# Second attention: DVE does a slot's event ahead of the copy of the turned head in place of behind it

## The chip, the cores and the metric

The kernel runs on one core of a Trainium2 chip. The core has five engines that take their instructions in order, each from its own queue: PE (matmuls and transposes, results to PSUM), DVE (vector work), ACT (activations), POOL (elementwise work) and SP (which issues DMAs). They meet at semaphores. The metric is the device time of the whole program in microseconds, the median of several runs; lower is better.

## The reference

Two layers are computed, each an attention with a residual behind it and then a mixture of experts. x is 4 chunks (the batch) of 512 tokens of width 128. The change lies in the second layer's attention:

```
q = (x @ Wq + bq).reshape(B, N, 16, 8)
k = (y @ Wk + bk).reshape(B, M, 16, 8)
v = (y @ Wv + bv).reshape(B, M, 16, 8)
scores = einsum('bnhd,bmhd->bhnm', q, k) / sqrt(8)
attn = softmax(scores, axis=-1)
out = einsum('bhnm,bmhd->bnhd', attn, v).reshape(B, N, 128)
h = relu(out @ W1 + b1)
return h @ W2 + b2
```

N is 512 and M is 154. Its result is added to x. The mixture behind it takes the layer norm of that sum as its router's input: it needs the transposed, normalised tokens and eight logits for each.

## The kernel before

The second attention runs from about 450 to 627 us of the profiled span, between the two mixtures. It has four bodies, one for each chunk b, and a body has 16 slots (g,i), written out in order: four groups g of four heads i. Every engine's program has the same slots; within a slot each engine does its part of head (g,i) or of an older one.

What happens to a head: PE makes its scores (L1948, four matmuls of 128x154 into one of two pairs of PSUM banks). DVE scans them for the negated row maximum (`scan`, L1801, two instructions). ACT takes the exponentials and their sums (L1722, four of them). DVE takes the reciprocal of the sums one slot later (`recip`, L1806), and POOL multiplies by it (`norm_head`, L1595 and L1596). One group later PE turns the head (`turn_head`, L1961, four transposes into one of two banks, `turn`), and in the next slot DVE copies it to SBUF (`turn_out`, L1812, `probs_t`). The last 26 of the 154 columns of four heads are gathered in `rests`, which PE turns behind head 3 as a fifth item (`probs_rt`). Another group later PE mixes: `mix_heads` (L1975) waits for the copies of a group's four heads, `mix_rests` (L1982) for that of its rests.

PE's `turn_head` waits until the copy before last is done, since two banks alternate (`turned1_out`).

Beside the heads each slot carries at most one or two "events", by a table (`layer1_slots`): matmuls that use one PSUM bank, `work1`, in turn. An event of slot (g,i) is the last thing that PE does in that slot; ACT and DVE take its result out during the next slot. Each event waits on PE until the one before it has left the bank (`work1_free`). Those with work on DVE are:
- Q3 in (0,0), and Q0, Q1, Q2 in (3,0), (3,1), (3,2): the queries of a quarter of the heads, three matmuls (L503 to L505). ACT writes them as the high half (L1671), behind the first two exponentials of its slot; DVE, which waits for that (`split1_hi`), writes the low half (L1773, `q`). Q0 to Q2 are for the next body, and the last body has none.
- W2 in (1,3): the feed-forward's second product (L1922). DVE adds it to x (L1778) and takes the layer norm's statistics (`out_first`, L712 to L717). At the end of slot (2,1) DVE normalises (`out_second`, L724, `xn_out`), with POOL's power of -1/2 (`rstd`) in between.
- XN in (2,2): the transposed normalised tokens (L1926), which ACT writes as a high half (L1695) and DVE as a low half (L1786, `xt_blo`).
- LT in (2,3): the router's logits, three matmuls (L503 to L505 with `gate_hi` and `gate_lo`), which DVE copies out (L1790, `gate_rows`).
- LTT in (3,3): the logits turned back (L1931), which DVE copies out (L1794).

W2, XN, LT and LTT of a body belong to the chunk before, so the first body (b = 0) has none of them; the last chunk's come behind the bodies.

In DVE's program a slot is: scan; reciprocal of the head before; the copies in `turns` (the head that PE turned in the slot before, and the rests behind head 3); the events in `waiting`. The copies are of the group before, so the first group of body 0 has none. Behind the last body DVE's `main` does what the last slot left over in the same order.

Of the kernel before, what the change touches and what calls it, by code (L numbers as in the profile page):

```python
# [160 lines left out]
def program(nc, a, out):  # L161
# [8 lines left out]
    with stack:  # L170
# [299 lines left out]
        def tokens(b):  # L470
            return x_tok[:, bass.ds(NT * b, NT), :]
# [20 lines left out]
        def settled(eng):  # L492

            eng.wait_ge(x_loaded, 16)
# [212 lines left out]
        def layernorm(dve, xn, r, ready):  # L707

            def first(b):
                x = tile_of(b)  # L710
                for t in range(NT):
                    at = vec.mark(nc.vector.bn_stats(stats[:, t, :], x(t)))  # L712
                hold(dve, vec.sem, at)
                for t in range(NT):
                    at = vec.mark(nc.vector.bn_aggr(moments[:, t, :], stats[:, t, :]))
                dve.wait_ge(vec.sem, at)
                nc.vector.tensor_scalar(r[:], moments[:, :, 1], EPS, None, ALU.add).then_inc(var_ready, 1)  # L717

            def second(b, n):
                x = tile_of(b)  # L720
                settled(dve)
                dve.wait_ge(rstd_ready, n)
                for t in range(NT):
                    last = nc.vector.tensor_scalar(xn[:, t, :], x(t), moments[:, t, 0:1], r[:, t:t + 1],  # L724
                                                   ALU.subtract, ALU.mult)
                last.then_inc(ready, 1)
            return first, second
# [1028 lines left out]
        def attention1_vector(dve):  # L1756
            out_first, out_second = layernorm(dve, xn_out, rstd_out, xn1_ready)
            def weights():
                dve.wait_ge(l1_loaded, L1_LOADS)
                nc.vector.tensor_scalar(bk_col, bk_col, DH1 ** -0.5, None, ALU.mult).then_inc(bk_scaled, 1)  # L1760
                dve.wait_ge(wq1_hi, 2)
                nc.vector.tensor_tensor(wq1[1][:], wq1_raw, wq1[0][:].bitcast(F32), ALU.subtract)
                nc.vector.tensor_tensor(gate1[1][:], gate1_raw, gate1[0][:].bitcast(F32), ALU.subtract).then_inc(wq1_lo, 1)

            def use(event, b, uses, before):

                n, kind = uses[event], event[0]
                held = first1[n - 1] if uses is FIRST_USES1 else work1
                if kind == "Q":
                    i = int(event[1])  # L1770

                    dve.wait_ge(split1_hi, split1_before(event, b, uses))
                    nc.vector.scalar_tensor_tensor(q1[64:P, i, :], held[64:P, :], bq_col[64:P, i:i + 1],  # L1773
                                                   q1[64:P, i, :].bitcast(F32), ALU.add, ALU.subtract).then_inc(work1_free, 1)
                elif event == "W2":
                    settled(dve)
                    dve.wait_ge(work1_ready, before + n)
                    nc.vector.tensor_tensor(tokens(b - 1), work1.rearrange("p (t d) -> p t d", t=NT), tokens(b - 1), ALU.add)\  # L1778
                        .then_inc(work1_free, 1)
                    settled(dve)  # L1780
                    dve.wait_ge(work1_free, before + n)
                    out_first(b - 1)
                elif event == "XN":
                    settled(dve)
                    dve.wait_ge(split1_hi, split1_before(event, b, uses))
                    nc.vector.tensor_tensor(row(xt_b[1], b - 1), work1, row(xt_b[0], b - 1).bitcast(F32), ALU.subtract)\  # L1786
                        .then_inc(work1_free, 1)
                elif event == "LT":
                    dve.wait_ge(work1_ready, before + n)
                    nc.vector.tensor_copy(gate_rows[:], work1).then_inc(work1_free, 1)  # L1790
                elif event == "LTT":
                    settled(dve)
                    dve.wait_ge(work1_ready, before + n)
                    nc.vector.tensor_copy(logits[:, bass.ds(NT * (b - 1), NT), :],  # L1794
                                          work1.rearrange("p (t e) -> p t e", t=NT)[:, :, 0:E1]).then_inc(work1_free, 1)

            def scan(b, g, i):
                for half in range(2):
                    t = slice(2 * half, 2 * half + 2)
                    dve.wait_ge(scores1_ready, 32 * b + (8 * g + 2 * i + half + 1))  # L1800
                    nc.vector.tensor_reduce(neg_max[g % 2][:, i, t], scores[i % 2][:, t, 0:CTX], AX.X, ALU.max, negate=True)\  # L1801
                        .then_inc(scores1_scanned, 1)

            def recip(b, g, i):
                dve.wait_ge(probs1_ready, 32 * b + (8 * g + 2 * i + 2))
                nc.vector.reciprocal(rden[g % 2][:, i, :], den[g % 2][:, i, :]).then_inc(recip1_ready, 1)  # L1806

            def turn_out(b, g, i):
                u = 5 * (g % 4) + i
                dve.wait_ge(turned1, 20 * b + (5 * g + i + 1))  # L1810
                dst = probs1_t[:, i, :] if i < GH else probs1_rt[:]
                nc.vector.tensor_copy(dst, turn[u % 2]).then_inc(turned1_out, 1)  # L1812

            def first():
                for event in LAYER1_FIRST:
                    use(event, 0, FIRST_USES1, 0)

            def body(b, post, nxt):
                begins = isinstance(b, int) and b == 0
                slots, uses, before = layer1_slots(post, nxt), USES1[post, nxt], uses1_before(b)  # L1820
                vec.begin(base[0] if begins else base[0] + (b - 1) * LN_MARKS)
                waiting, turns = carried
                for g in range(GROUPS):
                    for i in range(GH):
                        begun = not (begins and g == 0)
                        scan(b, g, i)
                        if i:
                            recip(b, g, i - 1)
                        elif begun:
                            recip(b, g - 1, GH - 1)  # L1830
                        for args in turns:
                            turn_out(*args)
                        for args in waiting:
                            use(*args)
                        waiting = [(event, b, uses, before) for event in slots[g, i]]
                        turns = [(b, g - 1, i)] * begun + [(b, g - 1, GH)] * (begun and i == GH - 1)
                        if post and (g, i) == (2, 1):
                            out_second(b - 1, b + 3 * BATCH)
                        if not post:
                            xa_ends[0]((g, i))  # L1840
                carried[:] = [waiting, turns]

            base, xa_ends, carried = [], [], [[], []]

            def main(xa_end):
                xa_ends.append(xa_end)
                base.append(vec.base + vec.n)
                chunks_flat(body)
                waiting, turns = carried
                for args in turns:  # L1850
                    turn_out(*args)
                for args in waiting:
                    use(*args)
                vec.begin(base[0] + LN_MARKS * (BATCH - 1))
                recip(BATCH - 1, GROUPS - 1, GH - 1)
                for i in range(GH + 1):
                    turn_out(BATCH - 1, GROUPS - 1, i)

            def end(event):
                if event == "LN":  # L1860
                    out_second(BATCH - 1, 4 * BATCH)
                else:
                    use(event, BATCH, END_USES1, uses1_before(BATCH))
            return weights, first, main, end

        def split1_before(event, b, uses):

            if uses is FIRST_USES1:
                return int(event[1]) + 1

            if uses is END_USES1:
                return 4 * BATCH + (BATCH - 1) + 1
            post = uses is not USES1[0, 1]
            within = {"Q3": 1, "XN": 2, "Q0": 2 + post, "Q1": 3 + post, "Q2": 4 + post}[event]
            if not post:
                return 3 + within
            return (b - 1) * 5 + (3 + 4 + within)
# [700 lines left out]
```

## Time and profile before

| | us |
|---|---|
| median of 3 runs (844.64 to 849.56) | 847.92 |
| the profiled execution, its time | 848.83 |
| the same, its span from first to last instruction | 847.0 |
| PE busy | 766.1 (90% of the span) |
| DVE busy | 601.0 (71%) |
| ACT busy | 538.6 (64%) |
| POOL busy | 456.7 (54%) |

Busy shares are means over four stages with different limits. A row of the timeline gives the start, the length, the engine, the line of the kernel, what is written from what, and in brackets the idle time just before it with what ended it. A matmul's length reaches to its modelled end, so the next one may start before it is over. ACT and DVE also show the end of one instruction overlapping the start of the next by a little.

### The profile page before, as it was taken

The numbers are of one execution on the slowest core, as the hardware profiler recorded it, in microseconds if no ns is written. First come the engines' busy times: TensorE is split into PE (matmuls) and PEld (weight loads), VectorE is DVE, ScalarE is ACT, GpSimd is POOL, SyncE is SP. The second block draws the span as 40 slices with busy tenths as digits, with TensorE's granted clock in tenths as the row PEclk, the third lists the DMA queues.
The fourth block names the chain that finished last, engine by engine and source line by source line (L and its number), as shares of the span: only waits on it lengthen the run. The fifth ranks groups of instructions, "written<-read, shape, count | busy, mean of one in ns | idle before, by whom it ended". The sixth has DMA issues, their size and how long they took to land.

```text
span 847.0 us, 13566 instructions
## 1 busy us (share of the span) xinstructions
PE 766.1 (90%) x4169; PEld 572.3 (68%) x4169; DVE 601.0 (71%) x1444; ACT 538.6 (64%) x1656; POOL 456.7 (54%) x556
## 2 busy tenths in 40 slices
PE   8998999898997988999996978788888999999997
PEld 7786676676674766777776656555556676768785
DVE  2566757758665774868767878778757995888785
ACT  1356655646643564555557886767658886778885
POOL 0335534454443674666677875665447543556464
PEclk9779999999999999999996899999999999999999
DMA  9500000200000215333250000000000002222120
GB/s 212 194 1 1 1 2 1 99 3 1 3 1 2 76 51 163 111 115 121 95 206 1 1 1 2 1 2 1 1 0 1 1 1 85 68 63 74 61 74 28
DMA packets 18785, 40.80 MB, mean 48 GB/s; under 512 B 2656, under 2 KB 9056, under 8 KB 18336
## 3 DMA queue, kind: packets, MB, share of 16 engines
q1 hardware_dynamic: 16688, 36.81, 13.3%
q10 hardware_dynamic: 2032, 3.20, 1.6%
q8 instruction: 31, 0.51, 0.3%
q14 instruction: 34, 0.28, 0.1%
HBM read 38.76 MB, written 1.25 MB: 47 GB/s over the span
## 4 chain that ended last, share of the span: by engine, by line
PE 49%; DVE 23%; ACT 10%; POOL 8%; issue 8%; DMA 1%; POOLq 0%; SPq 0%; DVEq 0%; ACTq 0%
POOL h_lo L1435 7%; PE psum L503 5%; PE psum L505 5%; PE psum L504 5%; ACT probs L1722 4%; PE psum L1070 4%; PE psum L1107 3%; PE psum L2154 2%; PE psum L1160 2%; PE psum L1086 2%; PE psum L2156 2%; PE psum L2155 2%; PE psum L1961 2%; PE psum L1078 2%; DVE neg_max L1801 2%
## 5 line engine op out<-in xcount | busy, mean ns | idle before, releaser
L1722 ACT ACTIVATE probs<-psum,neg_max 128x154 f32<-128x154 f32 x256 | 96.9, 400 | 36.1 <-DVE neg_max L1801 36.0
L1435 POOL TENSOR_TENSOR h_lo<-h,h_hi 128x512 fp32r<-128x512 f32 x68 | 87.8, 1292 | 50.8 <-ACT h_hi L1378 50.6
L680 ACT ACTIVATE probs<-psum,neg_max 128x150 f32<-128x150 f32 x256 | 95.1, 391 | 26.4 <-DVE neg_max L815 26.4
L2294 POOL TENSOR_TENSOR h_lo<-h,h_hi 128x512 fp32r<-128x512 f32 x40 | 54.1, 1353 | 57.2 <-ACT h_hi L2243 57.0
L553 POOL TENSOR_TENSOR rests<-probs,rden 128x88 f32<-128x88 f32 x64 | 21.5, 336 | 97.1 <-DVE rden L843 97.0
L2392 DVE TENSOR_TENSOR h<-psum,shares 128x512 f32<-128x512 f32 x80 | 54.0, 686 | 19.5 <-ACT psum L2233 18.3
L555 POOL TENSOR_TENSOR probs<-probs,rden 128x512 f32<-128x512 f32 x64 | 66.7, 1043 | 0.0
L1596 POOL TENSOR_TENSOR probs<-probs,rden 128x512 f32<-128x512 f32 x64 | 66.7, 1043 | 0.0
L1400 ACT ACTIVATE psum<-psum 128x512 f32<-128x512 f32 x64 | 37.2, 582 | 41.8 <-PE psum L505 41.3
L1801 DVE TENSOR_REDUCE neg_max<-psum 128x2 f32<-128x308 f32 x128 | 54.9, 471 | 12.5 <-PE psum L1948 12.2
L815 DVE TENSOR_REDUCE neg_max<-psum 128x2 f32<-128x300 f32 x128 | 54.5, 463 | 11.8 <-PE psum L505 9.4
L849 DVE COPY probs_t<-psum 128x512 f32<-128x512 f32 x64 | 43.1, 674 | 26.0 <-PE psum L1160 26.0
L1503 DVE TENSOR_TENSOR gated<-psum,shares 128x512 f32<-128x512 f32 x64 | 44.0, 688 | 24.3 <-ACT psum L1400 24.1
L503 PE MATMUL psum<-xt_bhi,w_both 128*128 (+1 forms) x136 | 56.4, 414 | 3.9 <-ACT psum L1400 2.2
L2233 ACT ACTIVATE psum<-psum,b_cols 128x512 f32<-128x512 f32 x80 | 52.6, 659 | 11.0 <-PE psum L505 9.6
L1378 ACT ACTIVATE h_hi<-h 128x512 fp32r<-128x512 f32 x68 | 42.5, 625 | 25.9 <-DVE h L1508 22.6
L2154 PE MATMUL psum<-h_hi,w2s_hi 128*128 128x512 f32 x128 | 52.4, 409 | 6.2 <-DVE h_lo L2294 3.3
L2243 ACT ACTIVATE h_hi<-h 128x512 fp32r<-128x512 f32 x80 | 49.9, 625 | 10.8 <-DVE h L2392 10.7
L1948 PE MATMUL psum<-keys,q 128*128 128x154 f32 x256 | 48.2, 310 | 7.8 <-ACT probs L1722 7.1
L1722 ACT ACTIVATION_READ_ACCUMULATOR probs<-psum,neg_max 128x1 f32 x256 | 55.3, 216 | 0.0
L504 PE MATMUL psum<-xt_blo,w_both 128*128 (+1 forms) x136 | 54.6, 401 | 0.0
L1508 DVE TENSOR_TENSOR h<-gated,psum 128x512 f32<-128x512 f32 x68 | 46.8, 688 | 10.9 <-POOL h_lo L1435 5.6
(262 smaller groups left out, 2296.1 us busy)
## 6 DMA issues: line engine op xcount, KB each, us to landing
shares<-share_dram SPq DMA_DIRECT2D x32, 512.0 KB, 3.7
shares<-share_dram SPq DMA_DIRECT2D x20, 256.0 KB, 3.5
raw<-in_w SPq DMA_DIRECT2D x2, 2048.0 KB, 11.1
raw<-in_w SPq DMA_DIRECT2D x1, 3264.0 KB, 12.9
share_first<-share_dram SPq DMA_DIRECT2D x8, 256.0 KB, 3.2
x_tok<-in_x SPq DMA_DIRECT2D x4, 256.0 KB, 15.2
act<-share_dram SPq DMA_DIRECT2D x4, 256.0 KB, 3.7
out<-x_tok SPq DMA_DIRECT2D x4, 256.0 KB, 3.1
```

What stands on the lines that cost most here:

```text
L503: nc.tensor.matmul(dst, w[0], x[0], start=True, stop=False)
L504: nc.tensor.matmul(dst, w[0], x[1], start=False, stop=False)
L555: nc.gpsimd.tensor_tensor(rows[:, :, 0:MAIN], rows[:, :, 0:MAIN], r.to_broadcast([P, NT, MAIN]), ALU.mult)\
L680: last = nc.scalar.activation(probs[g % 2][:, head, t, :], scores0[t][:, h, :], ACT.Exp, bias=neg_max[g % 2][:, head, t:t + 1], accum_out= ...
L815: nc.vector.tensor_reduce(neg_max[g % 2][:, pair, t], scores0[t], AX.X, ALU.max, negate=True)\
L1435: nc.gpsimd.tensor_tensor(h0_lo[e % SPLITS][:], h0[e % 2][:], h0_hi[e % SPLITS][:].bitcast(F32), ALU.subtract)\
L1596: nc.gpsimd.tensor_tensor(rows[:, :, 0:MAIN], rows[:, :, 0:MAIN], r.to_broadcast([P, NT, MAIN]), ALU.mult)\
L1722: last = nc.scalar.activation(probs1[g % 2][:, i, t, :], scores[i % 2][:, t, 0:CTX], ACT.Exp, bias=neg_max[g % 2][:, i, t:t + 1], accum_ou ...
L1801: nc.vector.tensor_reduce(neg_max[g % 2][:, i, t], scores[i % 2][:, t, 0:CTX], AX.X, ALU.max, negate=True)\
L2154: nc.tensor.matmul(dst, w[0], h, start=start, stop=False)
L2294: engine.tensor_tensor(h1_lo[u % 4][:], src[u % 4][:], h1_hi[u % 4][:].bitcast(F32), ALU.subtract)\
L2392: nc.vector.tensor_tensor(h1[u % 4][:], act1_held[u % 2], shares1[:, e % RING1, :], ALU.mult).then_inc(h1_done, 1)
```

## The change

In DVE's slot, and in the part behind the last body, the two loops change places: the events in `waiting` come first, then the copies in `turns`. No instruction is added or taken away, and no other engine's program changes.

```diff
@@ attention1_vector, body @@
                         elif begun:
                             recip(b, g - 1, GH - 1)
+                        for args in waiting:
+                            use(*args)
                         for args in turns:
                             turn_out(*args)
-                        for args in waiting:
-                            use(*args)
@@ attention1_vector, main @@
                 waiting, turns = carried
+                for args in waiting:
+                    use(*args)
                 for args in turns:
                     turn_out(*args)
-                for args in waiting:
-                    use(*args)
```

The first place is DVE's slot (3,1) of body 0, the first in which both an event and a copy are due: a scan (`neg_max`), a reciprocal (`rden`), the copy of head (2,0) and Q0's low half, then the next scan. Before:

```order
L1801 TENSOR_REDUCE neg_max<-psum 128x2 x2
L1806 RECIPROCAL rden<-den 128x4
L1812 COPY probs_t<-psum 128x512
L1773 SCALAR_TENSOR_TENSOR q<-psum,cols,q 64x512
L1801 TENSOR_REDUCE neg_max<-psum 128x2 x2
```

After:

```order
L1801 TENSOR_REDUCE neg_max<-psum 128x2 x2
L1806 RECIPROCAL rden<-den 128x4
L1773 SCALAR_TENSOR_TENSOR q<-psum,cols,q 64x512
L1812 COPY probs_t<-psum 128x512
L1801 TENSOR_REDUCE neg_max<-psum 128x2 x2
```

The copy has moved from ahead of Q0's low half to behind it. All the other Q slots read the same way.

The second place is DVE's slots (1,3) to (2,1) of body 1, where W2's event is (`x_tok` down to `rstd_out`, the statistics), with the copies of head (0,3) and of group 0's rests. Before:

```order
L1801 TENSOR_REDUCE neg_max<-psum 128x2 x2
L1806 RECIPROCAL rden<-den 128x4
L1812 COPY probs_t<-psum 128x512
L1812 COPY probs_rt<-psum 128x512
L1778 TENSOR_TENSOR x_tok<-psum,x_tok 128x512
L712 BN_STATS stats<-x_tok 128x6 x4
L499 MEMSET scrap 128x1
L715 BN_AGGR moments<-stats 128x2 x4
L717 TENSOR_SCALAR rstd_out<-moments 128x4
L1801 TENSOR_REDUCE neg_max<-psum 128x2 x2
```

After:

```order
L1801 TENSOR_REDUCE neg_max<-psum 128x2 x2
L1806 RECIPROCAL rden<-den 128x4
L1778 TENSOR_TENSOR x_tok<-psum,x_tok 128x512
L712 BN_STATS stats<-x_tok 128x6 x4
L499 MEMSET scrap 128x1
L715 BN_AGGR moments<-stats 128x2 x4
L717 TENSOR_SCALAR rstd_out<-moments 128x4
L1812 COPY probs_t<-psum 128x512
L1812 COPY probs_rt<-psum 128x512
L1801 TENSOR_REDUCE neg_max<-psum 128x2 x2
```

Both copies have moved from ahead of W2's five steps to behind them, directly ahead of the scan of (2,1).

The third place is DVE's slots (2,3) and (3,0) of body 1, with XN (`xt_blo`) and LT (`gate_rows`). Before:

```order
L1801 TENSOR_REDUCE neg_max<-psum 128x2 x2
L1806 RECIPROCAL rden<-den 128x4
L1812 COPY probs_t<-psum 128x512
L1786 TENSOR_TENSOR xt_blo<-psum,xt_bhi 128x512
L1801 TENSOR_REDUCE neg_max<-psum 128x2 x2
L1806 RECIPROCAL rden<-den 128x4
L1812 COPY probs_t<-psum 128x512
L1812 COPY probs_rt<-psum 128x512
L1790 COPY gate_rows<-psum 128x512
L1801 TENSOR_REDUCE neg_max<-psum 128x2 x2
```

After:

```order
L1801 TENSOR_REDUCE neg_max<-psum 128x2 x2
L1806 RECIPROCAL rden<-den 128x4
L1786 TENSOR_TENSOR xt_blo<-psum,xt_bhi 128x512
L1812 COPY probs_t<-psum 128x512
L1801 TENSOR_REDUCE neg_max<-psum 128x2 x2
L1806 RECIPROCAL rden<-den 128x4
L1790 COPY gate_rows<-psum 128x512
L1812 COPY probs_t<-psum 128x512
L1812 COPY probs_rt<-psum 128x512
L1801 TENSOR_REDUCE neg_max<-psum 128x2 x2
```

The copy of head (1,2) now stands behind XN's low half, and LT's copy out stands ahead of the copies of head (1,3) and of group 1's rests.

## Rows read from the trace of the kernel before

**Rows 1.** Windows: length, busy us of PE, PEld, DVE, ACT, POOL, clock, DMA.
```profile
450.00:627.00 177.00, 147.65 (x924) 104.40 (x925) 136.37 (x345) 126.81 (x577) 116.16 (x159) 0.91 0.00 1
...
520.00:522.00 2.00, 2.00 (x9) 1.65 (x8) 2.00 (x6) 1.53 (x9) 0.84 (x2) 0.56 0.01 4
```

**Rows 2.** Waits of the second attention, 450 to 627 us: total us, times, longest.
```profile
ACT probs L1722 <- DVE neg_max L1801: 36.0, 35, 2.9
...
DVE q L1773 <- ACT q L1671: 7.5, 13, 1.1
...
PE psum L503 <- DVE q L1773: 2.8, 3, 0.9
```

**Rows 3.** Timeline of slot (3,2), body 1: start us, length us, engine, line.
```profile
527.12 0.66 DVE L1812 COPY probs_t<-psum 128x512 f32<-128x512 f32 x1
...
527.39 0.69 ACT L1671 ACTIVATE q<-psum,cols 128x512 fp32r<-128x512 f32 x1
...
528.11 0.76 DVE L1773 SCALAR_TENSOR_TENSOR q<-psum,cols,q 64x512 fp32r<-64x512 f32 x1 [0.33 <-ACT q L1671]
...
528.90 0.86 DVE L1801 TENSOR_REDUCE neg_max<-psum 128x2 f32<-128x308 f32 x2
...
529.41 0.39 ACT L1722 ACTIVATE probs<-psum,neg_max 128x154 f32<-128x154 f32 x1 [0.59 <-DVE neg_max L1801]
```

**Rows 4.** Timeline where a body ends: after bodies 0, 1 and 3.
```profile
486.89 0.86 DVE L1801 TENSOR_REDUCE neg_max<-psum 128x2 f32<-128x308 f32 x2
...
530.60 0.66 PE L1961 MATMUL psum<-ident,rests 128*128 128x128 f32 x4 [0.25 <-DVE probs_t L1812]
...
530.87 0.76 DVE L1773 SCALAR_TENSOR_TENSOR q<-psum,cols,q 64x512 fp32r<-64x512 f32 x1 [0.33 <-ACT q L1671]
...
531.69 0.65 PE L1931 MATMUL psum<-ident,gate_rows 128*128 128x128 f32 x4 [0.43 <-DVE q L1773]
...
532.10 1.10 PE L1948 MATMUL psum<-keys,q 128*128 128x154 f32 x8
...
532.57 0.86 DVE L1801 TENSOR_REDUCE neg_max<-psum 128x2 f32<-128x308 f32 x2 [0.94 <-PE psum L1948]
...
534.73 0.18 DVE L1794 COPY logits<-psum 128x32 f32<-128x32 f32 x1
...
618.76 1.26 DVE L1812 COPY probs_t<-psum 128x512 f32<-128x512 f32 x2
...
620.50 1.07 PE L1975 MATMUL psum<-probs_t,v_main 128*32 128x512 f32 x8
```

**Rows 5.** Timeline of W2's slot (2,0) and the next, body 2.
```profile
556.28 0.69 DVE L1778 TENSOR_TENSOR x_tok<-psum,x_tok 128x512 f32<-128x512 f32 x1 [0.27 <-PE psum L1922]
...
558.48 0.85 DVE L1801 TENSOR_REDUCE neg_max<-psum 128x2 f32<-128x308 f32 x2
...
559.92 1.92 DVE L724 TENSOR_SCALAR xn_out<-x_tok,moments,rstd_out 128x128 f32<-128x128 f32 x4
559.95 1.04 POOL L1596 TENSOR_TENSOR probs<-probs,rden 128x512 f32<-128x512 f32 x1
...
561.76 0.85 DVE L1801 TENSOR_REDUCE neg_max<-psum 128x2 f32<-128x308 f32 x2
```

**Rows 6.** Timeline of XN and LT: body 1, and in body 2 the mixing.
```profile
519.53 0.69 DVE L1786 TENSOR_TENSOR xt_blo<-psum,xt_bhi 128x512 fp32r<-128x512 f32 x1 [0.48 <-ACT xt_bhi L1695]
...
520.27 0.79 PE L503 MATMUL psum<-xt_bhi,gate_hi 128*128 128x512 f32 x1
...
521.29 0.60 PE L505 MATMUL psum<-xt_bhi,gate_lo 128*128 128x512 f32 x1
...
522.24 1.07 PE L1975 MATMUL psum<-probs_t,v_main 128*32 128x512 f32 x8
...
522.76 0.85 DVE L1801 TENSOR_REDUCE neg_max<-psum 128x2 f32<-128x308 f32 x2
...
568.14 1.73 PE L1975 MATMUL psum<-probs_t,v_main 128*32 128x512 f32 x8
```

## The prediction

> **What bounds the kernel now.** I read the windows first, for the stretch of the second attention (about 450 to 627 us of the span). In its 177 us no engine is full: PE is busy 147.65 us, DVE 136.37, ACT 126.81 [rows 1]. A stage in which nothing is full is bound by a ring of waits, so the view of waits comes next. Its large entry that matters here is ACT: 35 times, 36.0 us in all, the exponentials wait for DVE's scan (the negated row maximum) [rows 2]. A scan that starts later is therefore, in most slots, an exponential that starts later. Third, the timeline of single slots, to see who holds up the scan.
>
> In a slot with a Q event [rows 3], DVE's copy of the turned head runs at 527.12. ACT writes its half of q at 527.39, after two exponentials of the same slot. DVE's half of q must wait for that and starts at 528.11; the next scan comes right behind it at 528.90, and ACT, which had been idle for 0.59 us, takes its next exponential at 529.41, half a microsecond into the scan. So the ring is scan, two exponentials, ACT's q, DVE's q, scan. The copy is beside it: it fills the time in which DVE waits for ACT, and 0.33 us of idle time are left behind it.
>
> **The change, part by part.** It adds and removes no instruction, and none of those that move issues a DMA. In eight of the 16 slots of a full body, DVE's event goes ahead of one or two copies. A copy of 128x512 takes 0.66 us [rows 3]; two in a row from 618.76 take 1.26 together [rows 4], so the next instruction starts 0.60 us after a copy, and 0.60 is what a copy costs the one behind it. The event cannot start sooner where it waits for ACT or PE anyway: 13 q events waited 7.5 us for ACT [rows 2], with the copy already out of the way. What the copy did in that gap it now does behind the event, ahead of the scan.
>
> *Q0, Q1, Q3.* Event at the same time, copy behind it, scan 0.60 us later, and ACT has no slack against the scan (0.59 us of idle time just before it) [rows 3]. Q0 and Q1 come in bodies 0, 1 and 2, Q3 with a copy in bodies 1, 2 and 3 (in body 0 no head has been turned yet, so nothing is swapped). That is 9 times 0.60, 5.4 us. The PE products behind these events are released by DVE's q, which does not move within the slot. Bounds: 0, if DVE found the event ready, to 0.66, the copy's whole duration.
>
> *Q2.* Here PE is pulled in. PE's turn of the group's rests waits for the copy of head 2 (two banks alternate, so it needs the copy before last); it started at 530.60 after a wait for that copy, and behind it in PE's queue stand LTT, at 531.69, released by q (530.87 to 531.63), and the next body's scores at 532.10, whose scan starts at 532.57 [rows 4]. After the change the copy runs from 531.66 to 532.32 and the turn starts at 532.37. Four transposes hold the next matmul off for 0.41 us (531.69 to 532.10): LTT at 532.78, the scores at 533.19, the scan at 533.66, 1.1 us later, in bodies 1 and 2. In body 0 there is no LTT and the scores were not waiting; the scan stood directly behind q at 486.89 [rows 4]. Now the copy ends at 487.55, the turn starts at 487.60, the scores at 488.01, and 0.47 later the scan, at 488.48: 1.6 us. Together 3.8 us.
>
> *LTT.* Its copy out takes 0.18 us [rows 4], some 0.1 until the next starts; it is ready, and goes ahead of two copies, of which the first releases the mixing matmuls. That is 0.1 us in two bodies. After the last body LTT waits for PE, which has it behind the turn of the rests: the mixing matmuls started at 620.50, right behind LTT, because the copy was long done [rows 4]; now they wait for LTT's copy and then the head's, 0.05 + 0.10 + 0.66 + 0.05, 0.9 us. Together 1.1 us.
>
> *W2.* This event is an addition to x and the statistics of the layer norm. It starts at 556.28, after 0.27 us of waiting for PE, with two copies in front of it that lay beside PE's W2; the scan behind it starts at 558.48 [rows 5]. The event stays where it is, and the two copies come behind it: 1.20 us. PE's mixing then waits for the first of them (done at 559.14), mixes for 1.07 us [rows 4] and turns head 0 (0.65, as LTT), so the copy of that head starts at about 560.9 and the normalising instructions at about 561.45, 1.5 us later than the 559.92 of before. But those four take 1.92 us and end where they do because POOL's multiply, 559.95 for 1.04 us, runs beside the first of them [rows 5]: from POOL's end at 560.99 to the next scan at 561.76 are 0.77 us. POOL's multiply goes by a reciprocal behind the scan, so it moves by at most 1.2 us and ends by 562.2, after the start at 561.45; from its end the 0.77 follow again. So the next scan is 1.0 to 1.2 us later; I take 1.1, with 1.5 as the upper bound. Three bodies: 3.3 us.
>
> The Trainium skill has a line on this: GPSIMD Engine Reference, section Specifications, says the SBUF interfaces are shared with VectorE, with contention for some forms of DVE instruction. The row agrees with it as far as one overlap can. Without any such sharing the three W2 slots would cost 4.5 us in place of 3.3.
>
> *XN and LT.* XN waits for ACT and starts at 519.53 as before. The copy that was ahead of it held a bank that PE's turn of the rests needs, and LT stands behind that turn on PE. Copy 520.13 to 520.79, turn from 520.84, LT's three matmuls from 521.25 in place of 520.27, so their end is at 522.87 in place of 521.89 [rows 6]. The scan of (3,0) is 0.60 us later meanwhile. LT's copy out, now ahead of two turned heads, waits for that end: 522.92, the copies at 523.52 and 524.12, the next scan at 524.72 in place of 522.76, and the mixing at 524.23 in place of 522.24 [rows 6]: 2.0 us. In body 2 the mixing ran from 568.14 for 1.73 us at a lower clock [rows 6], against 1.07 us elsewhere [rows 4]; by the same steps it would start some 1.65 us later, at 569.8, and end at 570.87 in place of 569.87, if the clock is up by then: 1.0 us. For the last body I take 1.5, between the two. Together 4.5 us; bounds 1.8 (three times the copy alone) and 6.
>
> **Sum:** 5.4 + 3.8 + 1.1 + 3.3 + 4.5 = 18.1 us. The profiled execution took 848.83 us (span 847.0), so 866.9; it was 0.9 above the median of 847.92, from which the same sum gives 866.0. I predict 866.5.
>
> Where does a stall go: ACT's wait for the scan grows, and PE's waits for copies (L1961 and L1975) become long. POOL has no part of its own. The mixture behind the stage starts with weights of the last mixing, so the delay is handed on.
>
> **The rivals.**
> *Only DVE's own shift counts.* If PE's turns and mixes find their copies in time after all, what is left is 12 Q slots and 3 XN at 0.60, W2 3.3 and LTT 0.2: 12.5 us, 861.3. For it: in a chain of several round trips a step can be lost to slack. Against it: PE already waits for exactly these copies at 530.60 [rows 4].
> *More time at the lower clock.* PE's granted clock was 0.56 of full speed between 520 and 522 us [rows 1], a mean of its two levels, 1.2 and 2.4 GHz. The change gives PE more waits. One mix loses 1.73 - 1.07 = 0.66 us; a drop over a slot with a mix and a product costs, as an estimate, twice that, 1.3. Two more in each of three bodies: 7.8 us, 874.7.
> *Not slower, by the bank that is single.* Events use one PSUM bank, turned heads two. If the event were ready when DVE gets to it, it would only trade places with the copy: the scan stays, and PE's next event starts up to 0.60 us earlier. PE waited 2.8 us for DVE's q ahead of products [rows 2]; all of it gone gives 848.83 - 2.8, 846.0. It decides as soon as ACT's q ends before DVE's reciprocal, at 527.12; it ended at 528.08 [rows 3]. The Trainium skill speaks for this side: Perfetto Trace Analysis, section Matmuls, says independent groups should rotate through banks, so that one is evacuated while the next is computed, and the single bank is the one that cannot. By that the bank that cannot rotate should be emptied first; the waits in front of q say that DVE cannot empty it earlier.
>
> **How the numbers follow.** My sum 0.65, DVE's shift alone 0.14, lower clock 0.13, not slower 0.08. The sum's own bounds (XN and LT at 1.8 or 6, W2 at 4.5) give 864 to 870. The range reaches to 859 below, to hold the second case, and to 873 above, for the nearer half of the clock case: some 0.85 of the whole. A measurement of this kernel can tell about 0.5% from no change, 843.7 to 852.2: slower 0.92, same 0.05, faster 0.03.
>
> **What would show it.** In the profile of the changed kernel, the Q slots of the timeline must read: reciprocal, idle time of about 1 us until ACT's q, q, copy, scan, at a pitch near 3.4 us instead of 2.8. The turn of the rests must wait behind q, and the three W2 slots must show the two copies between the statistics and the scan. PE's total wait for copies must grow by several us. DVE's busy time stays at 601. I am wrong if the scan follows DVE's q without the copy costing ACT anything, or if the three bodies lengthen by less than 3 us each.

## Result: 3.4% slower, and beyond the range

The changed kernel takes 876.95 us (872.86 to 879.0), the kernel before 847.72 in the same runs: a ratio of 1.0345, 95% interval 1.0309 to 1.0381. That is 29.2 us more, where the sum was 18.1. The sign was right; the time lies 4 us above the range.

The profiled execution of the changed kernel took 878.83 us, span 877.0 (before: 848.83 and 847.0). The mean granted clock fell from 0.961 to 0.938. From its page, the busy times:

```profile
PE 778.6 (89%) x4169; PEld 581.2 (66%) x4169; DVE 599.2 (68%) x1444; ACT 538.6 (61%) x1656; POOL 456.6 (52%) x556
```

DVE is as busy as before (601.0) and ACT too (538.6). PE executes the same 4169 matmuls and is busy 12.5 us longer (766.1 before). The same matmuls in more time point to a lower clock, and the sum had no term for that.

The view of waits of the changed kernel, over its second attention (engine and line, what it waited for, total us, times, longest), answers to [rows 2]:

```profile
POOL rests L1595 <- DVE rden L1806: 82.1, 46, 4.6
ACT probs L1722 <- DVE neg_max L1801: 56.7, 34, 4.1
DVE q L1773 <- ACT q L1671: 23.6, 13, 3.6
...
PE psum L1961 <- DVE probs_t L1812: 14.8, 10, 2.7
...
ACT q L1671 <- PE psum L505: 10.2, 6, 2.5
...
PE psum L1975 <- DVE probs_t L1812: 7.1, 12, 1.0
```

ACT's wait for the scan grew from 36.0 to 56.7 us, DVE's q for ACT from 7.5 to 23.6. PE's turns (L1961) waited 2.4 us for copies before and wait 14.8 now. The waits that the prediction named have grown. Two that it did not name grew as well. POOL, which is off the ring, waited 53.7 us for reciprocals before and waits 82.1 now. And ACT's half of q waits 10.2 us for the end of PE's product (L505), against 4.0 before. The kernel before, same view:

```profile
ACT q L1671 <- PE psum L505: 4.0, 6, 1.4
...
PE psum L1961 <- DVE probs_t L1812: 2.4, 7, 0.8
```

A product can end late because PE is slow or because PE was held up ahead of it. In e2 below, which has the changed order at the full clock, this wait is 3.4 us, so its growth here is the clock's.

A slot of the kind in [rows 3], from the timeline of the changed kernel, body 1, Q1 (start, length, engine and line, in brackets the idle time ahead and what ended it):

```profile
537.94 0.85 DVE L1801 TENSOR_REDUCE neg_max<-psum 128x2 f32<-128x308 f32 x2
...
538.82 0.18 DVE L1806 RECIPROCAL rden<-den 128x4 f32<-128x4 f32 x1
...
539.91 0.76 DVE L1773 SCALAR_TENSOR_TENSOR q<-psum,cols,q 64x512 fp32r<-64x512 f32 x1 [0.90 <-ACT q L1671]
...
540.70 0.69 DVE L1812 COPY probs_t<-psum 128x512 f32<-128x512 f32 x1
...
541.30 0.47 DVE L1801 TENSOR_REDUCE neg_max<-psum 128x2 f32<-128x308 f32 x1
```

Reciprocal, 0.90 us of idle time, q, copy, scan: from scan to scan 3.36 us. In the slot itself the prediction is met as it was written. The next slots, Q2 and the two behind it, go on like this:

```profile
544.06 0.69 DVE L1812 COPY probs_t<-psum 128x512 f32<-128x512 f32 x1
...
544.81 1.11 PE L1961 MATMUL psum<-ident,rests 128*128 128x128 f32 x4 [2.69 <-DVE probs_t L1812]
...
545.72 1.06 PE L1931 MATMUL psum<-ident,gate_rows 128*128 128x128 f32 x4
...
546.43 1.97 PE L1948 MATMUL psum<-keys,q 128*128 128x154 f32 x8
547.15 0.91 DVE L1801 TENSOR_REDUCE neg_max<-psum 128x2 f32<-128x308 f32 x2 [2.40 <-PE psum L1948]
...
549.00 1.94 PE L1975 MATMUL psum<-probs_t,v_main 128*32 128x512 f32 x8 [0.60 <-DVE probs_t L1812]
...
550.87 1.12 PE L1961 MATMUL psum<-ident,probs 128*128 128x128 f32 x4
...
551.63 0.78 PE L503 MATMUL psum<-xt_a_hi,wq_hi 128*128 128x512 f32 x1
...
553.89 0.76 DVE L1773 SCALAR_TENSOR_TENSOR q<-psum,cols,q 64x512 fp32r<-64x512 f32 x1 [3.49 <-ACT q L1671]
```

The turn of the rests waits for the copy behind q, as foreseen, for 2.69 us. And then it takes 1.11 us in place of 0.66, LTT 1.06 in place of 0.65, the eight score matmuls 1.97 in place of 1.10 [rows 4], the mixing 1.94 in place of 1.07. All of that lies on the ring: Q3's product ends late, so does ACT's q, and DVE stands idle for 3.49 us (0.72 in the same slot before). The windows of the changed kernel, columns as in [rows 1] (the last but two is the clock), show where this happens:

```profile
450.00:657.00 207.00, 156.93 (x927) 110.24 (x925) 135.22 (x352) 126.92 (x577) 116.88 (x162) 0.85 0.00 1
488.00:495.00 7.00, 5.78 (x25) 3.88 (x26) 3.77 (x9) 2.44 (x12) 3.03 (x5) 0.51 0.00 0
543.00:553.00 10.00, 7.59 (x32) 5.48 (x33) 4.66 (x11) 3.43 (x17) 3.83 (x6) 0.51 0.00 0
597.00:607.00 10.00, 6.81 (x30) 4.85 (x31) 4.81 (x12) 4.21 (x20) 4.39 (x7) 0.51 0.00 0
```

After each of bodies 0, 1 and 2 the clock stands at its lower level, 1.2 GHz, for 7 to 10 us. The kernel before has 1.00 behind its own body 0:

```profile
488.00:495.00 7.00, 6.10 (x42) 4.30 (x42) 5.83 (x13) 5.28 (x25) 4.39 (x7) 1.00 0.00 0
```

In windows of half a microsecond, the stretches at the lower level add up to 31.5 us in the attention before and 64.0 after.

The same can be counted step by step. There are 64 reciprocals of DVE in this stage, one for each head; the shift of each against the kernel before changes mostly where something is moved, and elsewhere where the clock of one of the two falls. Counted from the last one ahead of the first moved event (the reciprocal of body 0's slot (3,1)), since the profiles differ by up to 2.4 us on the way to it:

```
us                  forecast   changed kernel   with PE kept busy (e2, below)
Q0, Q1, Q3 (9)         5.4         11.5              4.8
Q2 (3)                 3.8          6.8              3.9
W2 (3)                 3.3          5.0              3.2
XN and LT (3)          4.5          4.4              3.9
LTT                    1.1          1.1              1.1
other slots            0            0.4             -0.4
sum                   18.1         29.2             16.5
```

### The profile page after: what moved, and what is told of

It is laid out like the page before. It is cut to its first block, busy times and chain, and to the rows that moved or that the text cites. A ratio compares the mean times of both kernels' runs of the same rounds, so it can differ in the third digit from the quotient of the medians.

```text
span 877.0 us, 13566 instructions
## 1 busy us (share of the span) xinstructions
PE 778.6 (89%) x4169; PEld 581.2 (66%) x4169; DVE 599.2 (68%) x1444; ACT 538.6 (61%) x1656; POOL 456.6 (52%) x556
## 4 chain that ended last, share of the span: by engine, by line
PE 49%; DVE 22%; ACT 11%; issue 9%; POOL 8%; POOLq 0%; DVEq 0%; ACTq 0%
POOL h_lo L1435 6%; PE psum L503 5%; PE psum L504 5%; PE psum L505 5%; ACT probs L1722 4%; PE psum L1070 4%; PE psum L1107 3%; DVE probs_t L1812 3%; PE psum L1975 2%; PE psum L1961 2%; PE psum L2154 2%; PE psum L1160 2%; PE psum L2156 2%; PE psum L2155 2%; PE psum L1086 2%
## 5 line engine op out<-in xcount | busy, mean ns | idle before, releaser
L1722 ACT ACTIVATE probs<-psum,neg_max 128x154 f32<-128x154 f32 x256 | 96.9, 400 | 57.1 <-DVE neg_max L1801 56.7
L1595 POOL TENSOR_TENSOR rests<-probs,rden 128x104 f32<-128x104 f32 x64 | 23.1, 361 | 82.3 <-DVE rden L1806 82.1
L2243 ACT ACTIVATE h_hi<-h 128x512 fp32r<-128x512 f32 x80 | 49.9, 625 | 10.8 <-DVE h L2392 10.7
L1722 ACT ACTIVATION_READ_ACCUMULATOR probs<-psum,neg_max 128x1 f32 x256 | 55.2, 215 | 0.0
L503 PE MATMUL psum<-xt_bhi,w1s_hi 128*128 128x512 f32 x128 | 53.3, 416 | 1.3 <-ACT psum L2233 1.3
L680 ACT ACTIVATION_READ_ACCUMULATOR probs<-psum,neg_max 128x1 f32 x256 | 54.3, 212 | 0.0
## 6 DMA issues: line engine op xcount, KB each, us to landing
x_tok<-in_x SPq DMA_DIRECT2D x4, 256.0 KB, 14.8
```

The source lines that it names most:

```text
L503: nc.tensor.matmul(dst, w[0], x[0], start=True, stop=False)
L680: last = nc.scalar.activation(probs[g % 2][:, head, t, :], scores0[t][:, h, :], ACT.Exp, bias=neg_max[g % 2][:, head, t:t + 1], accum_out= ...
L1722: last = nc.scalar.activation(probs1[g % 2][:, i, t, :], scores[i % 2][:, t, 0:CTX], ACT.Exp, bias=neg_max[g % 2][:, i, t:t + 1], accum_ou ...
```

## The experiments

Two theories. **A, the clock:** the steps of the sum are right at the full clock; the new waits of PE let its clock fall, and the matmuls behind them, now on the ring, cost the rest. **B, the chain:** the round trips through PE cost more than was summed, whatever the clock; the clock is low because PE waits, and costs nothing by itself. If PE is given matmuls to do while it waits, A wins back some 10 us and B nothing.

**e1, PE busy ahead of Q2.** In the changed kernel PE repeats the four transposes of a turn, with the same operands into the same bank, in the slots ahead of the rests' turn (`nxt` below: a further body follows; `post`: the body carries W2, XN, LT and LTT of the chunk before). Nothing that the kernel computes is changed.

```diff
-            def turn_head(b, g, i):
+            def turn_head(b, g, i, times=1):
...
-                for t in range(NT):
+                for t in list(range(NT)) * times:
...
-                            turn_head(b, g - 1, i)
+                            turn_head(b, g - 1, i, 6 if nxt and (g, i) == (3, 3) else 4 if nxt and (g, i) == (3, 2) else 1)
```

> The changed kernel, in which PE repeats the turns of heads (2,2) and (2,3) where it would wait in the slots of Q1's and Q2's results (three and five times more, 0.41 us each at the full clock; the same values are written again). Theory A: the 11 us that the change costs beyond the summed steps are PE's lower clock, which the longer waits bring on; with PE busy the clock stays at 1.0 from Q2 to Q3, where it was 0.50, and 7.8 us come back: 869. Theory B: the 11 us are further waits that the order makes, whatever the clock; then 877, or a little more for the added matmuls.

Measured: 868.26 us, 1.0262 [1.0213, 1.0312] against the kernel before. A said 869. The runs scatter from 866.08 to 876.59, and the profiled one was the longest, with low stretches around W2, XN and LT, where e1 fills nothing (Q0 of body 1 takes 2.35 us). Behind Q2, where it fills the wait, there is none even in this run: the Q2 steps are 1.62, 1.15 and 1.17 us and the Q3 steps 0.59, 0.69 and 0.69.

**e2, PE busy around W2 and XN too.** As e1, with the score in W2's slot (2,0) and the turn in slot (2,3) repeated as well.

```diff
-                            score(b, g + (i + 1) // GH, (i + 1) % GH, uses, before)
+                            score(b, g + (i + 1) // GH, (i + 1) % GH, uses, before, 6 if post and (g, i) == (2, 0) else 1)
...
-                            turn_head(b, g - 1, i)
+                            turn_head(b, g - 1, i, 6 if nxt and (g, i) == (3, 3) else 4 if nxt and (g, i) == (3, 2) else 4 if post and (g, i) == (2, 3) else 1)
```

> As the run before, and PE also repeats the scores of (2,1) in W2's slot (five times more) and the turn of head (1,3) in LT's slot (three times more), where it waits for copies. Theory A: the drops behind W2 and LT go too, about 3.5 us more: 865 to 866, close to the summed steps' 866. Theory B: 877.

Measured: 866.85 us, 1.0228 [1.0192, 1.0264], 10.1 us below the changed kernel, and the intervals are apart. PE has 192 matmuls more to do and the kernel is faster. Its windows over the stage and behind bodies 0 and 1:

```profile
450.00:643.00 193.00, 160.94 (x1110) 120.96 (x1110) 135.88 (x354) 127.86 (x579) 118.60 (x164) 0.96 0.00 1
487.00:494.00 7.00, 5.44 (x43) 4.60 (x47) 5.07 (x11) 3.73 (x17) 2.28 (x4) 1.00 0.00 0
540.00:550.00 10.00, 8.33 (x63) 6.39 (x62) 6.74 (x15) 4.92 (x23) 3.65 (x6) 1.00 0.00 0
```

and its timeline behind body 1, to be laid beside that of the changed kernel above:

```profile
538.34 2.78 PE L1961 MATMUL psum<-ident,probs 128*128 128x128 f32 x24
...
540.08 0.76 DVE L1773 SCALAR_TENSOR_TENSOR q<-psum,cols,q 64x512 fp32r<-64x512 f32 x1 [0.90 <-ACT q L1671]
...
540.87 0.69 DVE L1812 COPY probs_t<-psum 128x512 f32<-128x512 f32 x1
...
541.62 0.66 PE L1961 MATMUL psum<-ident,rests 128*128 128x128 f32 x4 [0.49 <-DVE probs_t L1812]
...
542.11 0.60 PE L1931 MATMUL psum<-ident,gate_rows 128*128 128x128 f32 x4
...
542.47 1.10 PE L1948 MATMUL psum<-keys,q 128*128 128x154 f32 x8
542.94 0.86 DVE L1801 TENSOR_REDUCE neg_max<-psum 128x2 f32<-128x308 f32 x2 [1.37 <-PE psum L1948]
```

The turn still starts behind the same copy; only the matmuls from it on are short again. From 467.5 us to the end of this attention there is no stretch at the lower clock. These steps come out close to the sum, Q2 at 1.62, 1.16 and 1.16 us, W2 at 1.06, 1.07 and 1.05. A holds: with the waits filled, 12.7 of the 29.2 us come back in the profiled stage (29.2 - 16.5) and 10.1 in the medians.

**e3 and e4, halves of the change.** e3 puts only the Q events ahead of the copies, e4 only the others (W2, XN, LT, LTT); the same edit stands in the loop and in the tail.

```diff
                         for args in waiting:
-                            use(*args)
+                            if args[0][0] == "Q":
+                                use(*args)
                         for args in turns:
                             turn_out(*args)
+                        for args in waiting:
+                            if not (args[0][0] == "Q"):
+                                use(*args)
```

> Only the Q events go ahead of the copies; W2, XN, LT and LTT stay behind them. By the summed steps alone 5.4 + 3.8 = 9.2 us over before, 857 (theory B puts the rest elsewhere); theory A adds the lower clock between Q2 and Q3 in three bodies, 7.8 us: 864.7.

> Only W2, XN, LT and LTT go ahead; the Q events stay behind the copies. By the summed steps 1.1 + 3.3 + 4.5 = 8.9 us over before, 856.6; theory A adds 1.7 us for the drop behind W2 and 2.0 for the longer one in front of Q0: up to 860.3. If the parts add up, this and the run before exceed the time of before by 29 us together.

Measured: e3 866.01 us, 1.0207 [1.0159, 1.0255]; e4 861.06, 1.0165 [1.0142, 1.0188]. Against 847.2 that is 18.8 and 13.9 us; the forecast's share was 9.2 for the Q events and 8.9 for the rest. A had said 864.7 for e3 and up to 860.3 for e4. Both halves cost more than summed, e3 most of all. Together they cost 32.7 us where the whole change costs 29.2, a difference within their intervals. e4's W2 steps show the price of one fall: in bodies 1 and 3, with the mixing behind them at the full clock, 1.07 and 1.05 us, and in body 2, where its clock was low from 561 to 564.5 us, 2.04.

**e5 and e6, the Q events split.** e5 moves Q2 alone (the condition reads `args[0] == "Q2"`), e6 Q0, Q1 and Q3 alone (`args[0] in ("Q0", "Q1", "Q3")`).

> Only Q2 goes ahead of its copy (three places). Summed steps: 3.8 us over before, 851.0, and that is all that a theory without the clock has. With PE's lower clock: PE waits in these places for the copy ahead of the turn of the rests, the clock falls there as in the changed kernel, and the slots from Q2 to Q3 lose a further 7.8 us in the three bodies together: 858.8.

> Only Q0, Q1 and Q3 go ahead; Q2 stays behind its copy. Nine copies on the path: 5.4 us, 852.6 by the summed steps. PE's long wait in front of the turn of the rests is not there, so the clock should stay up from Q2 to Q3 and the step at Q3 stay near 0.6 us; if the clock falls all the same for the longer waits in front of the products, up to 7.8 us more, 860.

Measured: e5 857.92 us, 1.0153 [1.0097, 1.021]; e6 855.04, 1.0117 [1.0063, 1.0171]. Moving three events costs 10.7 us in e5 and moving nine costs 7.8 in e6, though a Q2 step is 1.3 us and the others 0.6. The two intervals overlap; in the profiled stage it is 7.3 against 4.4 us. e5's timeline and window behind body 0, where the Q3 slot has the order of the kernel before (in this kernel the mixing is L1983 and the turn L1969):

```profile
487.85 1.93 PE L1983 MATMUL psum<-probs_t,v_main 128*32 128x512 f32 x8 [1.07 <-DVE probs_t L1812]
...
489.71 1.11 PE L1969 MATMUL psum<-ident,probs 128*128 128x128 f32 x4
490.48 0.78 PE L503 MATMUL psum<-xt_a_hi,wq_hi 128*128 128x512 f32 x1
...
492.87 0.76 DVE L1773 SCALAR_TENSOR_TENSOR q<-psum,cols,q 64x512 fp32r<-64x512 f32 x1 [1.31 <-ACT q L1671]
```

```profile
487.00:494.00 7.00, 6.15 (x21) 3.52 (x22) 4.01 (x10) 3.53 (x17) 3.03 (x5) 0.51 0.00 0
```

Nothing is moved in Q3's slot, and yet it is 1.91 us longer here and 1.92 behind body 1, by slow matmuls alone. Behind body 0 and body 1 the Q2 steps are 1.62 and 1.16, as summed; the price comes one slot later. Behind body 2 the clock falls sooner, as PE's turn of the rests starts, and the price is in the Q2 step itself: 2.24, with nothing at Q3. In e6, in the same places, the clock stays at 1.00 and the Q1 and Q3 steps are 0.59 to 0.60 each.

The two also part the waits of PE. In the changed kernel it waits 1.54 to 1.55 us for q ahead of Q2's product and then 2.67 to 2.69 us for the copy ahead of the turn of the rests. e5 has the second wait (2.08 to 2.10 us) and only 1.0 for q, and the clock falls behind it in all three bodies. e6 has the first (up to 1.6 us) and at most 0.9 ahead of the turn, and the clock does not fall there.

**b1 and b2, the same remedy for the kernel before.** It has its own low stretches [rows 1, 6]. b1 repeats turns and XN's transposes ahead of them; b2 adds repeats of a product, a score and a key product in body 0.

```diff
-                    for t in range(NT):
+                    for t in list(range(NT)) * (3 if uses is not END_USES1 else 1):
                         last = nc.tensor.transpose(dst[:, P * t:P * t + P], xn_out[:, t, :], ident[:])
...
-                            turn_head(b, g - 1, i)
+                            turn_head(b, g - 1, i, 2 if post and (g, i) in ((2, 1), (2, 2), (2, 3)) else 1)
...
-                                turn_head(b, g - 1, GH)
+                                turn_head(b, g - 1, GH, 2 if post and g == 2 else 1)
```

> The kernel before, in which PE repeats transposes where it waits around XN (heads (1,1) to (1,3) and group 1's rests twice, XN three times; same values). If the lower clock costs there too (0.50 for some 4 us in each of three bodies), the drops go and LT, scores and mixing run at 1.0: up to 1 us in each body, 844 to 847. If the clock does not matter there: 847.2 or a little more for the added transposes.

> As the run before, and in body 0 PE repeats Q3's product (three times more), the scores of (0,2) (three times more) and K0's product (once more), where it waits at the start of the stage. The clock is 0.50 there from 450 to 470 us in the kernel before, and PE has no idle time from 458 on. If the clock is kept up, the slots of body 0 go at the pace of body 2's and 3's: 2 to 4 us less, 841 to 845. Without an effect of the clock: 847.2 or a little more.

Measured: b1 845.57 us, 0.9997 [0.9968, 1.0025]; b2 845.03, 0.9976 [0.9947, 1.0005]. Neither differs from the kernel before. The stretch of [rows 1] is at the full clock in b1's windows:

```profile
518.00:522.00 4.00, 3.94 (x30) 2.76 (x29) 3.86 (x9) 2.49 (x14) 1.87 (x3) 1.00 0.01 4
```

The falls around XN and LT are gone: 31.5 us at the lower clock in the attention become 21.0. The medians are too coarse to show what that is worth, but the traces do. The step from one reciprocal to the next at Q0 of body 1, in the kernel before:

```profile
523.53 0.17 DVE L1806 RECIPROCAL rden<-den 128x4 f32<-128x4 f32 x1
...
527.03 0.18 DVE L1806 RECIPROCAL rden<-den 128x4 f32<-128x4 f32 x1
```

and in b1:

```profile
522.14 0.17 DVE L1806 RECIPROCAL rden<-den 128x4 f32<-128x4 f32 x1
...
525.11 0.18 DVE L1806 RECIPROCAL rden<-den 128x4 f32<-128x4 f32 x1
```

That is 3.50 us against 2.97. e5, which has no fall at this place and fills nothing there, has 2.96. Behind LT of the three bodies b1 is shorter by 0.53, 1.43 and 0.92 us, 2.9 in all, and b2 by as much. So the kernel before pays for its own falls, and at the rate of the others: 2.9 us for 10.5 at the lower clock, 0.28 for each, where the changed kernel loses 12.7 for the 47.0 that e2 takes away (64.0 to 17.0), 0.27 for each. The whole program does not show the 2.9 us because the part behind the attention, from its last reciprocal to the end, lasts from 226.1 us (the kernel before) to 229.1 (b1) in these profiled executions, though no edit touches it. Of b2, only a part of the low stretch in body 0 went away.

This gives a second yardstick. From the reciprocal of body 0's slot (3,1) on, e2 and b1 both run at 1.00, and e2 is 19.4 us longer than b1: that is the chain alone, against 18.1 summed. The other 9.8 of the 29.2 us are the clock's: 12.7 that the changed kernel loses, less 2.9 that the kernel before had lost already. e2's column in the table above counts those 2.9 us as a gain.

## Why the prediction was wrong

**What bounds the kernel** was read rightly: the ring scan, exponentials, ACT's q, DVE's q, with the copy beside it. ACT's wait for the scan grew by 20.7 us, the largest growth on the ring itself.

**Q0, Q1, Q3 (5.4):** 0.60 each was right but for Q0 of bodies 1 and 2, which stands behind LT (see there). The other slots where the clock was full show 0.59 to 0.61 in the changed kernel. Q3 took 1.92 to 2.48 and Q0 of body 1 2.57, for the clock; in e2 they took 0.59 to 0.70. Q0 of body 2 is 0.25 *shorter*, since the kernel before lost time there to its own fall ([rows 6], the mixing of 1.73 us).

**Q2 (3.8):** right, 3.9 in e2. The rival **Only DVE's own shift counts** had 0.60 here and 0.9 us less at the end; PE's turn does stand between q and the next scores, so it falls.

**LTT (1.1):** right in total, with 0.00 instead of 0.1 inside a body and 1.10 in the tail.

**W2 (3.3):** 3.2 in e2. The two copies do stand behind the statistics (changed kernel, body 1):

```profile
515.89 0.69 DVE L1778 TENSOR_TENSOR x_tok<-psum,x_tok 128x512 f32<-128x512 f32 x1 [1.44 <-PE psum L1922]
...
518.09 0.68 DVE L1812 COPY probs_t<-psum 128x512 f32<-128x512 f32 x1
...
518.69 0.68 DVE L1812 COPY probs_rt<-psum 128x512 f32<-128x512 f32 x1
518.87 1.93 PE L1975 MATMUL psum<-probs_t,v_main 128*32 128x512 f32 x8 [2.68 <-issue]
519.29 0.85 DVE L1801 TENSOR_REDUCE neg_max<-psum 128x2 f32<-128x308 f32 x2
...
520.62 1.04 POOL L1596 TENSOR_TENSOR probs<-probs,rden 128x512 f32<-128x512 f32 x1
...
521.89 0.69 DVE L1812 COPY probs_t<-psum 128x512 f32<-128x512 f32 x1 [1.66 <-PE psum L1961]
522.50 1.11 DVE L724 TENSOR_SCALAR xn_out<-x_tok,moments,rstd_out 128x128 f32<-128x128 f32 x4
```

The four normalising instructions take 1.11 us here, as POOL's multiply has ended by 521.66, against 1.92 beside it [rows 5]. In e2, body 2, they start 0.55 us into that multiply and take 1.33:

```profile
572.05 1.04 POOL L1596 TENSOR_TENSOR probs<-probs,rden 128x512 f32<-128x512 f32 x1
...
572.60 1.33 DVE L724 TENSOR_SCALAR xn_out<-x_tok,moments,rstd_out 128x128 f32<-128x128 f32 x4
```

The scan behind them starts at 573.86, 0.77 us after the multiply's end, as the prediction worked out, and this is why the 1.5 us of the upper bound did not come. The Trainium skill (GPSIMD Engine Reference, section Specifications) says that POOL's SBUF interfaces are shared with VectorE; the trace agrees with it, by the 1.11, 1.33 and 1.92 us.

**XN and LT (4.5):** 3.9 in e2, 1.3 in each body where 2.0, 1.0 and 1.5 were summed. For body 1 the reason is the clock, the other way round: LT's three matmuls were taken from [rows 6] at the lower clock (0.79 and 0.60 us for two of them); in e2, at the full clock, the same two take 0.48 and 0.40. But the delay does not end there. Laid against b1, e2 loses another 0.59 us at Q0 of bodies 1 and 2 (1.19 in place of 0.60) and 0.60 in the two slots behind LT of body 3, where nothing is moved. So the term measures 5.7 at the full clock and was too small; against the kernel before, that kernel's own fall hides the difference.

**The step that failed is the Sum.** It added the steps at the durations of PE's instructions in the kernel before, and so put the clock term at nothing. The runs show 12.7 us for it in the changed kernel, 9.8 more than the kernel before had lost to its own falls; the chain that was summed as 18.1 measures 19.4. By the prediction's own numbers PE was to stand still for some two microseconds ahead of each turn of the rests (532.37 in place of 530.60, with 0.25 of waiting there already); that it would come back slower was left to the rival **More time at the lower clock**, at 0.13. That rival's mechanism is what happened, and its size was close as well: 2.6 us for a body change against a measured 2.0, 2.9 and 2.8 (the excess of Q2 and Q3 over e2), 7.8 in all against 7.6. That they agree so closely is in part luck: the rival took 1.3 us in each of two slots, and the slots measured 0.7 to 1.1 at Q2 and 1.3 to 1.8 at Q3. Beside that the clock cost 1.9 us in Q0 of body 1, 1.9 in two of the W2 slots, and 1.3 in others (XN/LT and unmoved slots), which neither the sum nor the rival had.

**Not slower, by the bank that is single** falls: ACT's q still comes 0.90 us after DVE is free for it, so emptying the single bank first frees nothing earlier. The rule of the Trainium skill on rotating banks (Perfetto Trace Analysis, section Matmuls) decides nothing here: DVE's half of the emptying waits for ACT's half, and no order on DVE makes that earlier.

**The signs foretold** were all there: pitch 3.36 us, the turn of the rests behind q, the copies behind the statistics, PE's waits up by 12.4 us on L1961 alone, DVE's busy time unchanged. None of them was a sign for the clock; PE's busy time, 12.5 us up, would have been the one.

Left open: why the falls that are not filled come in some executions and not in others, which is e1's scatter. e2 is 19.6 us over the kernel before in the medians and 16.5 in the profiled stage; outside the stage its profiled execution took 4.8 us longer (2.2 ahead of it, 2.6 behind), where kernels with nothing moved there differ from the kernel before by up to 2.4 and 3.0 us too.

## What to carry to other kernels

When a change makes an engine wait longer, price the matmuls that come behind the wait at both levels of the clock, and ask whether they are on the ring; if so, that is a term of the sum and not a rival. An instruction that fills another engine's latency is not free to trade places with the one that waits: what was in the gap comes behind it. And where a fall of the clock is suspected, repeating a harmless matmul in the wait shows what the clock costs and what the chain costs. The kernel before needs the same remedy as a yardstick, since falls of its own are otherwise counted as a gain of the change.

## What was new about the hardware

PE's clock fell from 1.00 to 0.50 inside a wait of 2.67 to 2.69 us for a DVE copy in the changed kernel, 0.3 to 1.9 us after the wait began. In e5, where the wait is 2.08 to 2.10 us, it fell between the end of the wait and 1.8 us behind it. It held at 1.00 in the same places where 0.88 us were waited (e6), and where repeated transposes left 0.49 us of the wait (e2). The Trainium skill, TensorE: Matmul & The Clock Gate, section Loop structure matters more than you think, says that DVE copying a result out of PSUM does not break the PE's warmth, in a loop whose next matmuls follow at once. Here the next matmuls need the bank that the copy empties, and the clock falls; with other work for PE in the meantime it does not. A kernel can also do more matmuls in less time: e2 has 192 more than the changed kernel and takes 10.1 us less. And in both kernels a microsecond at the lower clock cost about 0.27 to 0.28 us, although PE runs at half speed in it: 12.7 us for 47.0, and 2.9 for 10.5.
